# A linear-attention kernel on one core: a semaphore for each producing operation, and a head's projection weights split stream by stream

## The chip, the cores and the metric

The kernel runs on one core of a Trainium2 chip. A core has five engines that are used here. TensorE (PE in the rows) multiplies matrices and writes into PSUM; VectorE (DVE), ScalarE (ACT) and GpSimd (POOL) do elementwise work; SyncE (SP) issues DMAs. Each engine works through an instruction list of its own, in order, and the lists meet only through semaphores: one engine's instruction raises a semaphore when it is done, another engine's instruction waits until the semaphore has reached a value. The metric is the device time of one execution, in microseconds; lower is better.

## The reference

Layer norm, then a gated linear attention with a recurrent state, times the SiLU of a feed-forward network with 4-bit weights, plus the residual. B = 4 sequences of T = 1024 tokens of 256 features, 16 key heads, two value heads for each, head size 128.

```python
xn  = layernorm(x)
qkv = conv4(xn @ W_qkv.T)          # causal, depthwise, 4 taps; split into q, k, v
z   = xn @ W_z.T
beta, decay = sigmoid(xn @ W_b.T), exp(-softplus(xn @ W_a.T + dt_bias) * exp(A_log))
k   = k / max(norm(k), 1e-12)
for t in range(T):                  # for each sequence and head; p = 2 value heads
    delta = (v[t] - k[t] @ state) * beta[t]
    state = state * decay[t] + outer(k[t], delta)
    o[t]  = q[t] @ state
out = (rmsnorm(o) * norm_w * silu(z)) @ W_out.T
y   = x + out * silu(ffn(xn))       # ffn: gate, up, down from 4-bit codes, block scales
```

## The kernel before, in words

`build` runs four parts one after the other: `norm_and_rates` (layer norm, and the decay and beta tables), `feed_forward`, `attention` and `combine` (the last product and the residual). Nearly all of the time is `attention`.

**Stages.** The 4096 tokens (4 sequences of 1024) are cut into 8 spans of 512. For each of the 16 heads the kernel goes over the 8 spans; one head and one span is a stage, 128 in all. A stage consists of chunks of 128 tokens (c = 0 to 3). In a chunk the recurrence is solved in matrix form: a triangular matrix has to be inverted (the levels `lv` 0 to 11 on PE, from 32x32 blocks up: `W5`, `TU5`, `W6` and `U6` are the last four), and then b1 (L901, `state` times key and query), b2 (L910, the inverse times `rhs`) and b3 (L918, L921, the state's update and the output) follow each other, chunk after chunk. Odd and even stages use buffers of their own (`f` = 0 or 1), and `state` is set to zero in each even stage, where a sequence begins.

**The order of the work.** `STEPS`, a list written out by hand, gives the order of all the steps of a stage, and each engine follows it and carries out of each step what is its part. The number beside a step says how many stages it runs ahead: 2 for projections (`proj` K, V0, V1, Q; L809 on PE), taps of the convolution (L1089 on DVE) and key products, 1 for the levels, 0 for the recurrence and the output. So a stage of the program holds work of three stages of the problem. `run` writes the list out for each engine: some stages before the loop, then a loop over heads, in it an inner loop that goes three times over two stages (stages 0 to 5), and two more stages in straight code (6 and 7). In stage 6 the projections of the next head's first span are made.

**Weights.** Each float32 weight block is split into a high and a low part for three fast matmuls in place of a slow one. `w_raw` (128 x 1024: K, Q, V0, V1) is loaded by DMA at the start of the head before; in stage 6, in the step `split` at the head of the list, ACT writes `w_hi` from all of it in one instruction and DVE `w_lo` in one (L1222). PE waits in the step `switch`, once, ahead of the K projection. `z_raw` is split in the same way in stage 7 (step `zsplit`). SP loads the next head's `wo`, `w_raw`, `cw_raw` and `z_raw` in `head_start`, which stands at the start of a head, ahead of stage 0; the statistics `st` and the rows of `decay` are loaded in the steps `stats` and `load`.

**Semaphores.** Each PSUM bank of `PJ`, `TP` and `SC` has a pair of semaphores: `full` is raised by whoever fills it, `free` by whoever empties it, and what is waited for is a count of uses, worked out from the stage's number (`pj`, `tp`, `sc`, `lv`; a stage uses an `SC` bank 11 times). `LV` has one `lv_full` and one `lv_free` for all twelve levels. Each value that is not a constant is worked out in a register where the wait stands. `wait` (L608 in the rows, as it is a helper) makes the instruction; a wait may be a row of its own or sit in the operation that follows.

```python
def wait(eng, s, value):
    value = value + ahead.get(s, 0)
    if not isinstance(value, int) or value > 0:
        eng.wait_ge(s, value)
# b1, chunk c, on PE
if c == 0 and f == 0:
    wait(pe, s_zero, (b + 2) // 2 if isinstance(b, int) else b // 2 + 1)
wait(pe, s_done, CPS * b + c)
for k in range(2):
    wait(pe, free["SC"][k], sc(b, 1 + 2 * c))
```

Of the lines in the rows: L809 projections, L865 and L869 levels, L882 level `W6`, L901 b1, L910 b2, L918 and L921 b3, L929 transposes of `o`; on DVE L1095 `key`, L1132 the last step of a stage's preparation (`compact`), L1161 the memset of `state`, L1164 `sz`, L1189 `o` of a chunk, L1195 `o` times its norm; on ACT L1010 the copies behind level `TU5`, L1035 `delta`, L1043 the squares of `o`; on POOL L766 `krn`, L787 `kdec`, L795 `orn`.

## Time and profile before

| what | value |
|---|---|
| runs | 6704.5, 6675.26, 6685.95 us; median 6685.95 |
| profiled execution | 6672.68 us, of which the span is 6670.9 |
| PE, matmuls | 5524.5 us busy, 83% of the span |
| DVE | 4326.8 us, 65% |
| ACT | 3017.8 us, 45% |
| POOL | 1326.8 us, 20% |
| granted TensorE clock, mean | 0.965 of full speed |

The span is the time from the first to the last recorded instruction; the execution's own time is 1.8 us more. A share of busy time says how full an engine is over the whole; where time is lost is read from single stages. A row of the windows view gives a stretch's ends and length in us, each engine's busy time in it with the number of its instructions, the granted clock (1.00 is full speed), the share of DMA time and GB/s. A row of the timeline gives start and duration in us, engine, line, operation, output<-inputs with their shapes, a count, and in square brackets how long the engine was idle just before and whose result ended that. A row of the groups gives after the count the busy time in us and the mean of one in ns, then the idle time ahead of these instructions and what ended most of it.

### The profile page before, as it was taken

To read this page: it belongs to the slowest core of one execution; us is meant where nothing else is said; L and a number is where in the kernel's file an instruction comes from. 1 tells how busy PE (TensorE), PEld (TensorE's weight loads), DVE (VectorE), ACT (ScalarE), POOL (GpSimd) and SP (SyncE) were. 2 spreads that over 40 slices of the span, in tenths; PEclk is the share of its full clock that TensorE was granted. 3 is DMA by queue.
4 is the path that set the end of the run, shared out by engine and by line. 5 is a ranking of instruction groups with operands and counts; after the bars stand their busy time and mean duration, and the time that the engine had idled before them with its cause. 6 is when DMAs were issued, how large, how long until landed. Compare 5 with 4: busy or idle time off the path is not lost. (4 is left out here: it accounts for less than half of the span.)

```text
span 6670.9 us, 254035 instructions
## 1 busy us (share of the span) xinstructions
PE 5524.5 (83%) x100940; PEld 4280.5 (64%) x100940; DVE 4326.8 (65%) x8448; ACT 3017.8 (45%) x9285; POOL 1326.8 (20%) x1046
## 2 busy tenths in 40 slices
PE   4399878888888888888888888888888888888885
PEld 1278766666666666666666666666666666666664
DVE  6633366666666666666666666766666666666666
ACT  2133344444444444444444544444444444444443
POOL 0000012222222222222222222222222222222221
PEclk7699989999999999999999999999999999999998
DMA  1100000000000000000000000000000000000002
GB/s 44 42 9 6 19 22 16 19 16 22 16 19 16 22 13 16 23 16 19 16 23 16 19 16 22 16 19 16 22 13 15 23 16 19 16 23 16 19 16 83
DMA packets 198331, 136.57 MB, mean 20 GB/s; under 512 B 46497, under 2 KB 180385, under 8 KB 196769
## 3 DMA queue, kind: packets, MB, share of 16 engines
q1 hardware_dynamic: 195040, 115.73, 6.3%
q8 instruction: 918, 15.04, 0.9%
q10 hardware_dynamic: 2176, 4.19, 0.2%
q14 instruction: 197, 1.61, 0.1%
HBM read 108.35 MB, written 11.53 MB: 18 GB/s over the span
## 5 line engine op out<-in xcount | busy, mean ns | idle before, releaser
L1089 DVE SCALAR_TENSOR_TENSOR conv<-raw,cw,conv 128x512 f32<-128x512 f32 x1170 | 869.9, 744 | 20.0 <-ACT conv L972 6.2
L901 PE MATMUL SC<-state,kq 128*128 128x256 f32 x2048 | 580.6, 406 | 151.8 <-DVE o L1189 98.6
L773 POOL TENSOR_TENSOR inv<-u_c,where 128x1024 f32<-128x1024 f32 x129 | 311.2, 2413 | 1837.5 <-DVE u_c L1144 1822.0
L1043 ACT ACTIVATE o_squares<-o 128x128 f32<-128x128 f32 x1024 | 308.1, 301 | 607.0 <-DVE o L1189 607.0
L1183 DVE SCALAR_TENSOR_TENSOR state<-state,st,SC 128x128 f32<-128x128 f32 x1024 | 310.4, 345 | 405.6 <-PE SC L921 405.2
L758 POOL TENSOR_SCALAR_AFFINE_SELECT decay<-decay 128x1024 f32<-128x1024 f32 x130 | 144.4, 1111 | 1934.0 <-DMA decay<-g_rows 1934.0
L1022 ACT ACTIVATE sz<-SC 128x512 f32<-128x512 f32 x256 | 151.4, 598 | 824.7 <-PE SC L809 822.7
L1144 DVE STREAM_TRANSPOSE u_c<-t_c 128x256 f32<-128x256 f32 x516 | 229.7, 445 | 437.2 <-ACT t_c L1004 431.6
L865 PE MATMUL LV<-t_c,off_c 32*32 32x32 f32 x33024 | 420.1, 196 | 107.6 <-issue 92.1
L809 PE MATMUL PJ<-xhi,w_hi 128*128 (+1 forms) x1040 | 454.5, 437 | 61.0 <-DVE w_lo L1222 61.0
L865 PEld LDWEIGHTS LV<-t_c,off_c 32*32 32x32 f32 x33024 | 352.8, 107 | 224.6 <-issue 188.9
L869 PEld LDWEIGHTS LV<-w_c,u_c 32*32 32x32 f32 x33024 | 354.0, 107 | 222.2 <-issue 188.7
L901 PEld LDWEIGHTS SC<-state,kq 128*128 128x128 f32 x2048 | 348.6, 193 | 228.0 <-DVE state L1183 109.2
L869 PE MATMUL LV<-w_c,u_c 32*32 32x32 f32 x33024 | 425.0, 196 | 83.5 <-issue 78.6
L1029 ACT ACTIVATE o_in<-SC,st 128x128 f32<-128x128 f32 x1024 | 319.6, 364 | 331.4 <-PE SC L901 304.5
L937 PE MATMUL SC<-o,wo 128*128 128x512 f32 x1024 | 460.3, 592 | 0.0
L910 PE MATMUL SC<-rhs,inv 128*128 128x128 f32 x2048 | 357.6, 298 | 76.9 <-issue 41.7
L918 PE MATMUL SC<-delta,kdec 128*128 128x128 f32 x2048 | 364.4, 297 | 62.8 <-issue 43.7
L809 PE MATMUL PJ<-xhi,w_lo 128*128 (+1 forms) x1040 | 415.6, 400 | 0.0
L809 PE MATMUL PJ<-xlo,w_hi 128*128 (+1 forms) x1040 | 414.0, 398 | 0.0
L1139 DVE TENSOR_TENSOR w_c<-LV,mask 128x256 f32<-128x256 f32 x516 | 217.7, 422 | 287.8 <-PE LV L865 287.7
L1173 DVE SCALAR_TENSOR_TENSOR rhs<-SC,st,val 128x128 f32<-128x128 f32 x1024 | 309.0, 343 | 99.4 <-PE SC L901 87.6
(168 smaller groups left out, 12719.8 us busy)
## 6 DMA issues: line engine op xcount, KB each, us to landing
decay<-g_rows SPq DMA_DIRECT2D x260, 256.0 KB, 4.2
w_raw<-in_w_kqv SPq DMA_DIRECT2D x17, 512.0 KB, 4.4
z_raw<-in_w_z SPq DMA_DIRECT2D x17, 256.0 KB, 3.7
ffn_gate<-fg SPq DMA_DIRECT2D x8, 512.0 KB, 3.1
wo<-in_w_out SPq DMA_DIRECT2D x16, 256.0 KB, 2.7
xb<-in_xT SPq DMA_DIRECT2D x8, 512.0 KB, 5.2
gb<-ffn_gate SPq DMA_DIRECT2D x8, 512.0 KB, 6.1
out<-gb ACTq DMA_DIRECT2D x8, 512.0 KB, 3.1
```

The lines of the kernel that those rows point to most:

```text
L773: pool.tensor_tensor(inv[f][:].rearrange("q u (k t) -> q u k t", k=BLKS), bc(u_c[:], 2, [P, UNITS, BLKS, BLK]), bc(where[:], 1, [P, UNITS, ...
L809: mm = pe.matmul(bank[:], w[:, par, x, :], src[:, par, at], start=n == 0, stop=n == 5)
L865: mm = pe.matmul(to[blk, u, :], off_c[blk, u, :], t_c[blk, u, :], start=True, stop=True)
L869: mm = pe.matmul(to[blk, u, :], u_c[blk, u, :], w_c[blk, u, :], start=True, stop=True)
L901: pe.matmul(SC[k][:, 0:2 * P], kq[f][:, c, k, :], state[:].rearrange("q p j -> q (p j)"), start=True, stop=True).then_inc(full["SC"][k], 1)
L910: mm = pe.matmul(SC[1][:, (2 + p) * P:(3 + p) * P], inv[f][:, 2 * c + p, :], rhs[:, p, :], start=True, stop=True)
L918: pe.matmul(SC[0][:, p * P:(p + 1) * P], kdec[:, c, p, :], delta[:, p, :], start=True, stop=True)
L937: mm = pe.matmul(SC[par][:], wo[:, p, par, :], og[:, p, :], start=p == 0, stop=p == 1)
L1029: ins = act.activation(o_in[:, p, :], SC[1][:, p * P:(p + 1) * P], ACT.Identity, scale=st[f][:, EG, 2 * c + p:2 * c + p + 1])
L1089: dve.scalar_tensor_tensor(out=to, in0=frm, scalar=cw[:, x, tap:tap + 1], in1=to, op0=ALU.mult, op1=ALU.add)\
L1173: ins = dve.scalar_tensor_tensor(out=rhs[:, p, :], in0=SC[0][:, p * P:(p + 1) * P], scalar=st[f][:, NEGEGP, 2 * c + p:2 * c + p + 1], in1= ...
L1183: ins = dve.scalar_tensor_tensor(out=state[:, p, :], in0=state[:, p, :], scalar=st[f][:, EGC, 2 * c + p:2 * c + p + 1], in1=SC[0][:, p * P ...
```

## The change

`attention` is written anew around the same operations. (1) Each producing operation has a semaphore of its own, for some of them one for each stream, chunk or level. Most are raised once per stage, so that the value waited for is the number of the stage plus a constant (`Index.done`), and the register that holds it is kept for the pair of stages. Each starts at `BEFORE` = 2, so that the first stages need no case of their own. (2) Waits that another wait of the same engine implies are gone: b1 of chunk c > 0 waits for `o_done` alone, b2 for the inverse only at chunk 0; level `W6` waits for `half_done`, which ACT raises behind the first of three copies. (3) `split` is one step for each stream, directly ahead of that stream's projection, and it copies and subtracts 256 columns; `switch` is gone, and each of the four projections has a wait for `wlo_done` of its own. `cw` is copied stream by stream too. (4) The inner loop goes twice over two stages (`LOOPED` = 4), and four stages stand in straight code. (5) `load` stands at the head of the list and no longer at its end; the load of `wo` is a step behind `y` in the last stage of a head, `wo`'s wait stands once per head. (6) `norm_and_rates` and `feed_forward` end with a block in which GpSimd clears their semaphores. The other steps stand in the same order. L608 has become L669 where the register is made, and a wait without a register now has the line of its operation; L809 is L849, L865 to L882 are L872 to L880 and more, L901 is L952, L910 L961, L918 L970, L1222 L1128, L1095 L1149.

```diff
-        (("split",), 0), (("decay",), 2), (("z",), 0), (("switch",), 0), (("proj", K_), 2), (("lv", 0), 1),
+        (("load",), 2), (("decay",), 2), (("z",), 0), (("split", 0), 2), (("proj", K_), 2), (("lv", 0), 1),
         (("kdec",), 0), (("tap", K_, 1), 2), (("lv", 5), 1), (("place",), 1), (("exp", 0), 2), (("b3", 1), 0),
-        (("lv", 6), 1), (("b1", 2), 0), (("zsplit",), 0), (("lv", 7), 1), (("b2", 2), 0), (("proj", V0_), 2),
-        (("tap", K_, 0), 2), (("b3", 2), 0), (("lv", 8), 1), (("b1", 3), 0), (("tap", V0_, 2), 2),
-        (("tap", V0_, 1), 2), (("tap", V0_, 0), 2), (("stats",), 1), (("ktr",), 2), (("b2", 3), 0),
-        (("proj", V1_), 2), (("lv", 9), 1), (("b3", 3), 0), (("tap", V1_, 2), 2), (("lv", 10), 1), (("proj", Q_), 2),
-        (("on",), 0), (("tap", Q_, 2), 2), (("exp", 1), 2), (("kback",), 2), (("tap", Q_, 1), 2),
-        (("tap", Q_, 0), 2), (("oT",), 0), (("tap", V1_, 1), 2), (("lv", 11), 1), (("kk", 0), 2), (("kk", 1), 2),
-        (("qk", 0), 2), (("qk", 1), 2), (("y",), 0), (("tap", V1_, 0), 2), (("load",), 2), (("compact",), 2),
+        (("lv", 6), 1), (("b1", 2), 0), (("zsplit",), 1), (("lv", 7), 1), (("b2", 2), 0), (("split", 2), 2),
+        (("proj", V0_), 2), (("tap", K_, 0), 2), (("b3", 2), 0), (("lv", 8), 1), (("b1", 3), 0),
+        (("tap", V0_, 2), 2), (("tap", V0_, 1), 2), (("tap", V0_, 0), 2), (("stats",), 1), (("ktr",), 2),
+        (("b2", 3), 0), (("split", 3), 2), (("proj", V1_), 2), (("lv", 9), 1), (("b3", 3), 0), (("tap", V1_, 2), 2),
+        (("lv", 10), 1), (("split", 1), 2), (("proj", Q_), 2), (("on",), 0), (("tap", Q_, 2), 2), (("exp", 1), 2),
+        (("kback",), 2), (("tap", Q_, 1), 2), (("tap", Q_, 0), 2), (("oT",), 0), (("tap", V1_, 1), 2),
+        (("lv", 11), 1), (("kk", 0), 2), (("kk", 1), 2), (("qk", 0), 2), (("qk", 1), 2), (("y",), 0), (("wo",), 1),
+        (("tap", V1_, 0), 2), (("compact",), 2),
...
+        class Index:
+
+
+            def __init__(self, eng, base, shift, made):
+                self.eng, self.base, self.shift, self.made = eng, base, shift, made
+
+            def done(self, ago=0, each=1, left=0):
+                n = (self.shift - ago + 1 + BEFORE) * each - left
...
+        TURN = {s[1]: n for n, (s, _) in enumerate(sorted(((s, ahead) for s, ahead in STEPS if s[0] == "split"),
+                                                          key=lambda item: -item[1]))}
+
+        def weights(eng, h, each, left=0):
+            return each - left if h is None else eng.snap(h * each + (2 * each - left))
+
...
+                with eng.Fori(0, LOOPED // 2) as pair:
+                    base = eng.snap(h * HEAD_STAGES + pair * 2)
+                    tok = eng.snap(pair * SEQ)
+                    made = {}
+                    for i in range(2):
+                        go(base, made, i, lambda n: tok + n * SPAN, None, h)
+                base = eng.snap(h * HEAD_STAGES + LOOPED)
+                made = {}
+                for i in range(HEAD_STAGES - LOOPED):
+                    go(base, made, i, lambda n: (LOOPED + n) % HEAD_STAGES * SPAN, LOOPED + i, h)
```

On PE the waits of the levels and of the recurrence (the first lines are those of `lv`, then b1 and b2; the new function `level` is called for `lv`):

```diff
-                        wait(pe, lv_free, LVUSES * a + n)
-                        if n == 0:
-                            wait(pe, compacted, PREP * (a + 1))
-                        elif small(n) and n % 2:
-                            wait(pe, u_done, SMALL * a + (n + 1) // 2)
-                        elif n == TU5:
-                            wait(pe, u_done, SMALL * a + SMALL)
-                        elif n == W6:
-                            wait(pe, placed, 2 * (a + 1))
-                        if not isinstance(a, int):
-                            pe.sem_inc(passed[2], 1)
...
+                def level(n, f, at):
+                    if n == 0:
+                        wait(pe, prep_done, at.done())
+                    elif n == W6:
+                        wait(pe, half_placed, at.done())
+                        wait(pe, half_done, at.done())
+                    else:
+                        if n == 1:
+                            wait(pe, lv_free[U6], at.done(1))
+                        elif n == U6:
+                            wait(pe, lv_free[TU5], at.done())
+                        wait(pe, lv_free[n - 1], at.done())
+                    if not isinstance(at.base, int):
+                        pe.sem_inc(passed[2], 1)
...
-                        if c == 0 and f == 0:
-                            wait(pe, s_zero, (b + 2) // 2 if isinstance(b, int) else b // 2 + 1)
-                        wait(pe, s_done, CPS * b + c)
-                        for k in range(2):
-                            wait(pe, free["SC"][k], sc(b, 1 + 2 * c))
+                        if c:
+                            wait(pe, o_done[c - 1], at.done())
+                        else:
+                            wait(pe, sz_done, at.done())
+                            if f:
+                                wait(pe, s_done[CPS - 1], at.done(1))
+                            else:
+                                wait(pe, s_zero, at.done())
+                        for k, full in ((0, ks_full[c]), (1, qs_full)):
                     elif s[0] == "b2":
                         c = s[1]
-                        wait(pe, free["SC"][0], sc(b, 1 + 2 * c) + 1)
-                        wait(pe, free["SC"][1], sc(b, 1 + 2 * c) + 1)
-                        wait(pe, lv_free, LVUSES * (b + 1))
-                        wait(pe, placed, 2 * (b + 1))
+                        if c == 0:
+                            wait(pe, lv_free[U6], at.done())
+                        wait(pe, rhs_done[c], at.done())
+                        wait(pe, oin_done[c], at.done())
```

The split on ACT (first the new lines, then the old) and on DVE, and PE's wait ahead of a projection:

```diff
+                    if s[0] == "split":
                         x = s[1]
+                        wait(act, w_in, weights(act, h, 16))
+                        wait(act, pj_full, at.done(1, 4, 3 - NTH[x]))
+                        act.activation(w_hi[:, :, x, :], w_raw[:, :, x, :], ACT.Copy).then_inc(whi_done, 1)
...
-                    wait(act, w_in, 16 * h + 32)
-                    wait(act, cw_in, 16 * h + 32)
-                    act.activation(w_hi[:], w_raw[:], ACT.Copy).then_inc(whi_done, 1)
-                    act.activation(cw[:], cw_raw[:], ACT.Copy).then_inc(cw_done, 1)
-                    wait(act, cw_done, h + 2)
...
+                    if s[0] == "split":
+                        x = s[1]
+                        wait(dve, whi_done, weights(dve, h, 4, 3 - TURN[x]))
+                        dve.tensor_tensor(w_lo[:, :, x, :], w_raw[:, :, x, :], w_hi[:, :, x, :].bitcast(F32),
+                                          ALU.subtract).then_inc(wlo_done, 1)
...
-                    wait(dve, whi_done, h + 2)
-                    dve.tensor_tensor(w_lo[:], w_raw[:], w_hi[:].bitcast(F32), ALU.subtract).then_inc(wlo_done, 1)
-                    wait(dve, cw_done, h + 2)
...
+                        if first:
+                            wait(pe, wlo_done, weights(pe, h, 4, 3 - TURN[x]))
```

On ACT `split` waits for `pj_full`, that is until PE has made the same stream's projection of the span before.

PE's list around the first b1 of an even stage (stage 0 of a loop's pair), before, from behind level 0 (L865) to b2:

```order
L608 ISA
L608 ISA [waits s_zero]
L608 REGISTER_ALU [waits s_done]
L901 MATMUL SC<-state,kq 128x256 [waits free_SC0]
L901 MATMUL SC<-state,kq 128x256 [waits free_SC1]
L608 REGISTER_ALU
L608 ISA [waits lv_free]
L869 MATMUL LV<-w_c,u_c 32x32 [waits u_done]
L869 MATMUL LV<-w_c,u_c 32x32 x31
L608 REGISTER_ALU
L608 REGISTER_ALU [waits lv_free,free_SC1,free_SC0]
L910 MATMUL SC<-rhs,inv 128x128 [waits placed]
```

The same place after:

```order
L872 MATMUL LV<-t_c,off_c 32x32 x31
L669 REGISTER_ALU
L952 MATMUL SC<-state,kq 128x256 [waits s_zero,sz_done]
L952 MATMUL SC<-state,kq 128x256
L876 MATMUL LV<-w_c,u_c 32x32 [waits lv_free11,lv_free0]
L876 MATMUL LV<-w_c,u_c 32x32 x31
L961 MATMUL SC<-rhs,inv 128x128 [waits oin_done0,rhs_done0,lv_free11]
L961 MATMUL SC<-rhs,inv 128x128
L872 MATMUL LV<-t_c,off_c 32x32 [waits lv_free1]
L872 MATMUL LV<-t_c,off_c 32x32 x31
```

The matmuls stand in the same order. Level 0 is L872 now (its last 31 matmuls are the first row), and between it and L901 (now L952) three rows of registers and waits have become one; L910 (now L961) had two rows of its own ahead of it and has none.

DVE's list from the last step of stage 5 to the first `sz` of stage 6, before. The branch is that of the inner loop, and the next head's `w_lo` is one row of 1024 columns:

```order
L1132 STREAM_TRANSPOSE t_c<-u_c 128x256 [waits compacted]
L673 REGISTER_ALU
L673 COMPARE_AND_BRANCH
L608 REGISTER_ALU
L1222 TENSOR_TENSOR w_lo<-w_raw,w_hi 128x1024 [waits whi_done]
L608 ISA [waits cw_done]
L608 ISA [waits full_SC1]
L1161 MEMSET state 128x256 [waits s_done]
L608 ISA
L1164 SCALAR_TENSOR_TENSOR sz<-sz,SC 128x512 [waits z_tanh_done]
```

The same place after. The loop's end lies two stages earlier, `state` and `sz` come first, and the row of `w_lo` (K's) has 256 columns:

```order
L1186 STREAM_TRANSPOSE t_c<-u_c 128x256 [waits u0_done]
L669 REGISTER_ALU
L1213 MEMSET state 128x256 [waits s_done3,qs_full]
L1216 SCALAR_TENSOR_TENSOR sz<-sz,SC 128x512 [waits th_done0]
L1216 SCALAR_TENSOR_TENSOR sz<-sz,SC 128x512 [waits th_done1]
L669 ISA
L1128 TENSOR_TENSOR w_lo<-w_raw,w_hi 128x2x128 [waits whi_done]
L1191 TENSOR_TENSOR w_c<-LV,mask 128x256 [waits lv_full0]
```

Further on in stage 6, DVE's list from chunk 3's `rhs` to that chunk's `o`, after; L1128 here is the subtraction for V1, behind `key` and ahead of the state's update. Before, this row was not there:

```order
L1227 SCALAR_TENSOR_TENSOR rhs<-SC,st,val 128x128 [waits ks_full3]
L1227 SCALAR_TENSOR_TENSOR rhs<-SC,st,val 128x128
L1143 SCALAR_TENSOR_TENSOR conv<-raw,cw,conv 128x512 [waits pj_free2]
L1143 SCALAR_TENSOR_TENSOR conv<-raw,cw,conv 128x512 [waits conv_step2] x2
L1149 TENSOR_TENSOR key<-TP,krn 128x512 [waits kdec_done,krn_done]
L669 REGISTER_ALU
L1128 TENSOR_TENSOR w_lo<-w_raw,w_hi 128x2x128 [waits whi_done]
L1242 SCALAR_TENSOR_TENSOR state<-state,st,SC 128x128 [waits s_done2,so_full3]
L1242 SCALAR_TENSOR_TENSOR state<-state,st,SC 128x128
L1247 TENSOR_TENSOR o<-o_in,SC 128x256
```

The subtraction for V0 stands further up, behind the level 7 transpose, the one for Q behind `w_half` (L1206), both directly ahead of their projections in the list of steps.

## Rows read from the trace of the kernel before

**Rows 1.** The page, section 1: busy time, share of the span and instructions.

```profile
PE 5524.5 (83%) x100940; PEld 4280.5 (64%) x100940; DVE 4326.8 (65%) x8448; ACT 3017.8 (45%) x9285; POOL 1326.8 (20%) x1046
```

**Rows 2.** Windows: stages 0, 1, 2, 5, 6 of head 7; stage 6 of head 5.

```profile
3394.80:3442.50 47.70, 39.56 (x764) 31.09 (x764) 29.92 (x62) 21.36 (x69) 10.17 (x8) 0.93 0.13 37
3442.50:3484.90 42.40, 37.63 (x765) 29.14 (x764) 29.86 (x61) 21.25 (x69) 10.18 (x8) 1.00 0.06 16
3484.90:3529.00 44.10, 38.14 (x765) 29.34 (x765) 30.30 (x62) 21.59 (x69) 10.17 (x8) 1.00 0.06 15
...
3616.50:3659.40 42.90, 37.53 (x766) 29.32 (x765) 29.93 (x61) 21.25 (x69) 10.19 (x8) 1.00 0.06 15
3659.40:3705.00 45.60, 37.27 (x765) 29.18 (x764) 31.40 (x63) 22.30 (x71) 10.18 (x8) 1.00 0.05 14
...
2945.50:2993.40 47.90, 39.91 (x765) 30.92 (x764) 31.44 (x63) 22.30 (x71) 10.34 (x8) 0.93 0.05 14
```

**Rows 3.** Line L608, PE's sequencer: count, ns least/median/most, from and to.

```profile
L608 PEldq ALU_OP  x4496: 32/32/37, 891.2 to 6608.3; - x196
L608 PEldq EVENT_SEMAPHORE  x2511: 51/51/3052, 832.3 to 6609.4; - x194
```

**Rows 4.** Timeline, head 7, stage 6: ahead of chunk 2's L901, and of L929.

```profile
3679.94 0.41 DVE L1189 TENSOR_TENSOR o<-o_in,SC 128x256 f32<-128x256 f32 x1
3680.50 1.10 PE L901 MATMUL SC<-state,kq 128*128 128x256 f32 x4 [0.53 <-DVE o L1189]
...
3696.41 1.23 DVE L1195 TENSOR_TENSOR o<-o,orn 128x1024 f32<-128x1024 f32 x1 [1.22 <-POOL orn L795]
3697.69 1.09 PE L929 MATMUL SC<-ident,o 128*128 128x128 f32 x8 [1.21 <-DVE o L1195]
```

**Rows 5.** Timeline, the same stage: V1's projection to level `W6`.

```profile
3688.95 0.47 PE L809 MATMUL PJ<-xhi,w_hi 128*128 128x512 f32 x1
...
3690.71 1.04 POOL L766 TENSOR_TENSOR krn<-ksq,minus_half 128x4 f32<-128x4 f32 x1 [0.35 <-POOL ksq L763]
3691.78 0.69 DVE L1095 TENSOR_TENSOR key<-TP,krn 128x512 f32<-128x512 f32 x1 [1.51 <-POOL krn L766]
3692.44 0.76 ACT L1010 ACTIVATE inv<-LV 32x256 f32<-32x256 f32 x2
3692.95 0.41 DVE L1189 TENSOR_TENSOR o<-o_in,SC 128x256 f32<-128x256 f32 x1
3693.34 1.11 PE L882 MATMUL LV<-t_half,off 64*64 64x64 f32 x16 [1.04 <-ACT inv L1010]
3693.48 0.31 ACT L1043 ACTIVATE o_squares<-o 128x128 f32<-128x128 f32 x1 [0.28 <-DVE o L1189]
```

**Rows 6.** Line L673, the inner loop's branch, PE's sequencer.

```profile
L673 PEldq COMPARE_BRANCH  x48: 82/3354/3944, 977.2 to 6520.1; - x48
```

**Rows 7.** Timeline, head 7, stage 0: the head's first memset to chunk 0's b3.

```profile
3401.92 0.27 DVE L1161 MEMSET state<- 128x256 f32 x1 [3.41 <-issue]
3402.79 1.29 PE L901 MATMUL SC<-state,kq 128*128 128x256 f32 x4 [2.92 <-DVE sz L1164]
...
3408.03 1.22 PE L918 MATMUL SC<-delta,kdec 128*128 128x128 f32 x4 [0.77 <-POOL kdec L787]
```

**Rows 8.** Timeline, head 7, stage 6: the split and the K projection.

```profile
3663.41 0.45 DVE L1132 STREAM_TRANSPOSE t_c<-u_c 128x256 f32<-128x256 f32 x1
...
3663.88 1.23 DVE L1222 TENSOR_TENSOR w_lo<-w_raw,w_hi 128x1024 fp32r<-128x1024 f32 x1
3665.24 0.49 PE L809 MATMUL PJ<-xhi,w_hi 128*128 128x512 f32 x1 [2.75 <-DVE w_lo L1222]
3665.29 1.22 DVE L1164 SCALAR_TENSOR_TENSOR sz<-sz,SC 128x512 f32<-128x512 f32 x2
```

**Rows 9.** Groups by line: the subtraction for `z_lo`, 512 columns.

```profile
L1218 DVE TENSOR_TENSOR z_lo<-z_raw,z_hi 128x512 fp32r<-128x512 f32 x17 | 11.8, 693 | 28.3 <-ACT z_hi L1054 28.3
```

**Rows 10.** Timeline, the same stage 6: V0's projection and chunk 2's `delta`.

```profile
3682.92 0.48 PE L809 MATMUL PJ<-xhi,w_hi 128*128 128x512 f32 x1
3683.20 0.39 ACT L1035 ACTIVATE delta<-SC 128x256 f32<-128x256 f32 x1 [0.41 <-PE SC L910]
```

690 lines of the change are left out of this document (354 added, 336 removed).

## The prediction, made before the changed kernel had run

> **What bounds the kernel now.** I began with the page: TensorE's matmuls fill 83% of the span, no other engine more than 65% [rows 1]. The program's 128 stages (16 heads, 8 stages each) take almost all of it, so I read one head (7, counted from 0) stage by stage in the windows view. An undisturbed stage (1 and 5) lasts 42.4 and 42.9 us, stage 2, behind a backward jump of the two-stage loop, 44.1, the head's first 47.7, and stage 6, in which the next head's weights are split, 45.6 [rows 2]. The reader is to see that from stage 1 to stage 6 PE is busy for 37.3 to 38.1 us whatever the length: lengths differ by what PE waits. A wait is worth what it holds PE back, so I then read the timeline of these stages for PE's gaps and for the engine that ended each.
>
> **Fewer register and wait instructions.** In the built programs the looped pair of stages has 824 matmul instructions on PE before and after. Beside them stand 163 that set registers, wait, signal or branch before, and 72 after, and in the straight code 148 for two stages before and 112 for four after. Over a head that is 637 against 256, some 48 per stage fewer, at 32 ns for a register sum and 51 for a wait [rows 3]: 1.5 to 2.4 us of PE's sequencer a stage. Most of it lies beside matmuls already queued. What shows is the time from a release to a start. With one wait at the head of a step it is 0.05 us (`o` ends at 3697.64, L929 starts at 3697.69); where several waits and sums stand between it is 0.15 (`o` ends at 3680.35, L901 starts at 3680.50) [rows 4], and 0.12 for ACT's squares behind an `o` (3693.36 to 3693.48) [rows 5]. L901 now has one wait where it had three; I give it 0.09 back, `state` and the squares 0.05 each, L910 and `o_in` together 0.07. In a stage that touches L901 of chunk 3 (0.14) and of chunk 2 (0.12), L910 of chunk 3 (0.07) and of chunk 0 (0.08), matmuls behind a projection or a level (0.09), and the chain to `oT` (0.2): 0.7 us, an estimate from these latencies. Times 128 is 90 us. It could be nothing (PE then waits for the slower of two engines) and could be 1.9 us a stage, 240 in all; I take 90, as the measured latencies give it.
>
> One wait goes that looks large and pays nothing. Level `W6` (L882) is kept waiting 1.04 us until ACT has made two `inv` copies, 0.76 us together; afterwards only the `t_half` copy ahead of them has to be done. But behind it stands L929, which waits 1.21 us for `o`, by way of ACT's squares, POOL's two powers and DVE's product, and this chain starts from chunk 3's b3, ahead of `W6` [rows 4, 5]. PE reaches L929 earlier by 0.76 and waits there longer by 0.76: 0 us. If the chain were shorter by more than my 0.2, up to 0.76 would come free, within the upper bound.
>
> **Fewer jumps.** The loop runs twice per head, over stages 0 to 3, where it ran three times, over 0 to 5, so 16 taken jumps fall away. A taken jump holds PE's sequencer for 3.35 us [rows 6]; PE works off its queue meanwhile, and what remains shows in stage 2: 44.1 against a mean of 42.65 in stages 1 and 5 [rows 2]. Of these 1.45 us 0.27 is the memset of `state` [rows 7], which only even stages have, so 1.2 x 16 = 19 us (0 to 28).
> The Trainium skill ("Advanced Engine Details and Errata", Control Flow Timing) gives a compare-and-branch about 108 ns. By it 16 jumps would be 2 us and the sum below 17 higher. PE's row here disagrees by a factor of 30.
>
> At the head's own jump DVE stands idle for 3.41 us before its memset, and PE 2.92 behind it [rows 7]. That jump stays, and DVE's code for a head stays as long (493 instructions in the built program before, 489 after). I cost it at 0.
>
> **SP's order.** In a head's first stage POOL's `decay` waits for a DMA that SP issues after four weight loads and the statistics; `kdec` follows it, and PE waits 0.77 us for that at L918 [rows 7]. With "load" ahead of "stats" one DMA and two waits leave SP's path, and four short waits come in. I take 0.5 us x 16 = 8 (0 to 12).
>
> **Weights split stream by stream.** This costs. Before, DVE subtracts all 1024 columns at once (1.23 us), ahead of the memset and the two `sz` products. PE waits 2.75 us and goes on at 3665.24 [rows 8]. For 256 columns: 512 take 0.69 and 1024 take 1.23, so 0.42 by the straight line [rows 8, 9]; ACT's copy I take as 0.4 likewise.
> K: DVE's order is now transpose (ends 3663.86), memset 0.27, products 1.22, subtraction 0.42: 3665.8, and PE goes on 0.6 later than before. The first b1 then no longer waits for `sz`: +0.3 net.
> V0: its copy stands behind ACT's `delta` (ends 3683.59), so 3684.0 and with the subtraction 3684.5, PE at 3684.6; the projection started at 3682.92 [rows 10]: +1.7, and chunk 2's b3 stands behind it.
> V1: its subtraction stands on DVE behind `key`, and `key` waits for POOL's `krn`. `key` ends at 3692.47, the subtraction at 3692.9, PE at 3693.0; the projection started at 3688.95 [rows 5]: +4.1. Level 9 and chunk 3's b3, with which the chain to `oT` starts, are behind it.
> Q: `w_half` and the subtraction delay it by about 0.8, which the wait before L929 swallows: 0.
> TensorE's clock: in head 5 the mean granted clock of stage 6 was 0.93 and it took 47.9 us; in head 7 it was 1.00 and 45.6 [rows 2]. A stall of 4 us at V1 should bring one more drop to the lower of the two levels; I take 1.3 us, half of what that stretch cost in head 5.
> Sum 0.3 + 1.7 + 4.1 + 1.3 = 7.4, less 0.1 where loading of PE's instructions catches up: 7.3 x 16 = 117 us. Bounds: 4 us per head (no drop, half of V0 hidden), 64; and 10.5 (two drops), 168.
>
> **The ends.** Two blocks that clear semaphores with a barrier each, an estimate of 2 us each, and splits one by one in the lead-in, 3: +7 (2 to 20). The `cw` copies lie in ACT's idle time; ACT is 45% busy [rows 1].
>
> **Sum.** -90 - 19 - 8 + 117 + 7 = +7 us on the profiled execution's own 6672.7 (1.8 of it outside the span): 6680. The median of the runs shown is 13.3 higher, so 6693. The measurement tells no change up to 0.5%, 33 us.
>
> **Rivals.**
> (1) Faster. PE's sequencer is the bottleneck more often than its gaps say: 1.5 us a stage instead of 0.7, 192 us. For it: 637 against 256. Against it: the 0.05 us behind a release where one wait stands. -192 - 19 - 8 + 117 + 7 = -95: 6591 on the median's scale. The same side comes out if only V1 is cheap, because `key` comes early (its chain holds waits of 0.35 and more on POOL [rows 5]) and no drop follows: 3.5 x 16 = 56 less than the forecast, 6637.
> (2) Slower. The split decides: V0, V1 and Q stall PE one after the other in stage 6, two stalls bring a low stretch, and the stage costs 10.5 us more. With 0.3 us gained per ordinary stage it decides from (38 + 33 + 16) / 16 = 5.4 us per head on; at 10.5 the sum is -38 - 19 - 4 + 168 + 7 = +114: 6800; with 0.7 per stage it is +62: 6748. For it: the place of `w_lo` behind `key`. Against it: nothing in a row shows Q's delay passing L929's wait.
> (3) The change does little: control work and jumps are hidden, and V1's stall is swallowed downstream. -20 + 40: 6706.
>
> **Numbers.** Forecast together with (3) 0.45, own range 6653 to 6719; rival (1) 0.32; rival (2) 0.23. The range of 8 in 10 takes in most of both: 6585 to 6765. Faster 0.32, same 0.45, slower 0.23.
>
> **What would show it.** Stage 6 of a head at 51 to 54 us, with PE idle about 4 us before V1's projection until DVE's `w_lo`, and about 1.5 us before V0's. Stages 4 and 5 within 0.5 us of each other, near 42.5; stage 2 near 43.4. L882's wait below 0.4 us and L929's near 1.8. L901 0.05 us behind `o`. Wrong would be stage 6 under 48 (the split is hidden), ordinary stages under 41.5 (control instructions were worth more), or no idle 3.4 us of DVE at the head's jump.

## The result: 3.9% slower

The changed kernel takes 6946.06 us (median of 4 runs, 6941.65 to 6948.59) where the kernel before took 6685.95: a ratio of 1.0385, with an interval of 1.0362 to 1.0409, or 260 us more. I had forecast 6693 us, with 6765 as the upper end.

Section 1 of the page, of the changed kernel (it answers to [rows 1]):

```profile
PE 5729.2 (83%) x100940; PEld 4470.7 (64%) x100940; DVE 4380.3 (63%) x8499; ACT 3002.2 (43%) x9387; POOL 1350.2 (19%) x1046
```

PE does the same 100940 matmuls and is busy for 205 us longer. That says more than any wait: the matmuls themselves became slower. The windows view of the whole attention, from the first z projection to the last stage, first of before and then of after (columns as in [rows 2]; the number behind POOL is the granted clock):

```profile
890.70:6569.00 5678.30, 4850.94 (x97030) 3764.08 (x97028) 3851.96 (x7844) 2740.62 (x8810) 1294.59 (x1016) 0.99 0.07 18
```

```profile
903.20:6836.60 5933.40, 5051.98 (x97031) 3951.49 (x97029) 3904.82 (x7893) 2724.58 (x8906) 1317.11 (x1016) 0.94 0.07 17
```

Of 255 us more, 201 are PE's busy time, at a granted clock of 0.94 where it was 0.99; 54 are waiting. (The two profiled executions differ by 273 us: the first z projection also starts 12.5 us later, and what follows the last stage's start is 5.7 us longer.) The same view of head 7's stages 1, 2, 5 and 6, and of stage 6 of head 4, after:

```profile
3584.62:3627.95 43.33, 37.80 (x766) 29.34 (x765) 29.81 (x61) 21.17 (x69) 10.40 (x8) 1.00 0.06 15
3627.95:3672.57 44.62, 38.62 (x766) 30.32 (x765) 30.05 (x62) 21.24 (x69) 10.36 (x8) 0.96 0.06 14
3757.88:3800.64 42.76, 37.42 (x765) 29.45 (x764) 29.81 (x61) 21.14 (x69) 10.33 (x8) 1.00 0.07 15
3800.64:3857.13 56.49, 42.28 (x766) 32.45 (x765) 34.69 (x66) 22.72 (x77) 10.37 (x8) 0.91 0.05 12
2668.64:2731.23 62.59, 46.82 (x765) 36.02 (x765) 35.17 (x66) 22.72 (x77) 10.53 (x8) 0.81 0.04 11
```

Against [rows 2] the reader is to see two things. Stage 6 has grown from 45.6 us to 56.5 in head 7 and to 62.6 in head 4, and the two differ mostly by PE's busy time (42.28 and 46.82) and clock (0.91 and 0.81), and by only 1.6 us in what PE waits. And stage 2 shows a granted clock of 0.96 where it had 1.00. As a mean over the first 15 heads, with the borders at the first z matmul of each stage, stage 6 went from 46.97 to 60.17 us (PE's busy time up by 6.5, its waits by 6.7), which makes 211 us for 16 heads. In the other seven stages together the busy time went up by 6.2 us per head and the waits down by 3.4, which makes 46 us.

Where PE waits in stage 6, in head 7's timeline: the four projections K, V0, V1 and Q, and between them DVE's subtraction for V0 and for V1.

```profile
3806.80 0.50 PE L849 MATMUL PJ<-xhi,w_hi 128*128 128x512 f32 x1 [3.01 <-DVE w_lo L1128]
...
3825.25 2.24 DVE L1128 TENSOR_TENSOR w_lo<-w_raw,w_hi 128x256 fp32r<-128x256 f32 x1 [0.66 <-ACT w_hi L1009]
3827.54 0.50 PE L849 MATMUL PJ<-xhi,w_hi 128*128 128x512 f32 x1 [3.05 <-DVE w_lo L1128]
...
3838.30 0.42 DVE L1128 TENSOR_TENSOR w_lo<-w_raw,w_hi 128x256 fp32r<-128x256 f32 x1
3838.77 0.79 PE L849 MATMUL PJ<-xhi,w_hi 128*128 128x512 f32 x1 [3.60 <-DVE w_lo L1128]
...
3846.43 0.50 PE L849 MATMUL PJ<-xhi,w_hi 128*128 128x512 f32 x1 [1.58 <-DVE w_lo L1128]
3848.78 1.09 PE L980 MATMUL SC<-ident,o 128*128 128x128 f32 x8 [0.26 <-DVE o L1253]
```

And the two waits that the new wait of `W6` trades against each other, in head 7's stage 1 (they answer to L882 and L929 in [rows 4, 5]):

```profile
3615.32 1.11 PE L889 MATMUL LV<-t_half,off 64*64 64x64 f32 x16 [0.23 <-issue]
3620.32 1.09 PE L980 MATMUL SC<-ident,o 128*128 128x128 f32 x8 [1.87 <-DVE o L1253]
```

0.23 and 1.87 where it was 1.04 and 1.21: as forecast, PE gains nothing. What I did not see is that one wait of 1.9 us is not the same as two of about 1.1.

### The profile page after: what moved, and what is told of

It is laid out like the page before. It is cut to its first block and busy times, and to the rows that moved or that the text cites. A ratio compares the mean times of both kernels' runs of the same rounds, so it can differ in the third digit from the quotient of the medians.

```text
span 6944.2 us, 238645 instructions
## 1 busy us (share of the span) xinstructions
PE 5729.2 (83%) x100940; PEld 4470.7 (64%) x100940; DVE 4380.3 (63%) x8499; ACT 3002.2 (43%) x9387; POOL 1350.2 (19%) x1046
## 5 line engine op out<-in xcount | busy, mean ns | idle before, releaser
L1143 DVE SCALAR_TENSOR_TENSOR conv<-raw,cw,conv 128x512 f32<-128x512 f32 x1170 | 886.9, 758 | 26.8 <-ACT conv L1033 13.0
L952 PE MATMUL SC<-state,kq 128*128 128x256 f32 x2048 | 597.2, 416 | 164.5 <-DVE sz L1216 112.2
L811 POOL TENSOR_TENSOR inv<-u_c,where 128x1024 f32<-128x1024 f32 x129 | 325.1, 2520 | 1771.7 <-DVE u_c L1196 1607.5
L849 PE MATMUL PJ<-xhi,w_hi 128*128 128x512 f32 (+1 forms) x1040 | 474.4, 456 | 211.5 <-DVE w_lo L1128 211.5
L872 PE MATMUL LV<-t_c,off_c 32*32 32x32 f32 x33024 | 439.6, 196 | 163.0 <-issue 150.1
L872 PEld LDWEIGHTS LV<-t_c,off_c 32*32 32x32 f32 x33024 | 361.8, 108 | 293.3 <-issue 254.9
L952 PEld LDWEIGHTS SC<-state,kq 128*128 128x128 f32 x2048 | 361.9, 197 | 228.9 <-DVE sz L1216 124.7
L988 PE MATMUL SC<-o,wo 128*128 128x512 f32 x1024 | 479.4, 612 | 0.0
L961 PE MATMUL SC<-rhs,inv 128*128 128x128 f32 x2048 | 369.8, 305 | 88.4 <-ACT o_in L1089 72.2
L849 PE MATMUL PJ<-xhi,w_lo 128*128 128x512 f32 (+1 forms) x1040 | 435.8, 419 | 0.0
L849 PE MATMUL PJ<-xlo,w_hi 128*128 128x512 f32 (+1 forms) x1040 | 432.9, 416 | 0.0
L876 PE MATMUL LV<-w_c,u_c 32*32 32x32 f32 x33024 | 403.8, 196 | 21.2 <-issue 18.5
L849 PEld LDWEIGHTS PJ<-xhi,w_hi 128*128 128x128 f32 x1040 | 208.8, 201 | 266.4 <-DVE w_lo L1128 211.3
```

Of the source, the lines that this page charges most:

```text
L811: pool.tensor_tensor(inv[f][:].rearrange("q u (k t) -> q u k t", k=BLKS), bc(u_c[:], 2, [P, UNITS, BLKS, BLK]), bc(where[:], 1, [P, UNITS, ...
L849: mm = pe.matmul(bank[:], w[:, par, x, :], src[:, par, at], start=n == 0, stop=n == 5)
L872: mm = pe.matmul(to[blk, u, :], off_c[blk, u, :], t_c[blk, u, :], start=True, stop=True)
L876: mm = pe.matmul(to[blk, u, :], u_c[blk, u, :], w_c[blk, u, :], start=True, stop=True)
L952: pe.matmul(SC[k][:, 0:2 * P], kq[f][:, c, k, :], state[:].rearrange("q p j -> q (p j)"), start=True, stop=True).then_inc(full, 1)
L961: mm = pe.matmul(SC[1][:, (2 + p) * P:(3 + p) * P], inv[f][:, 2 * c + p, :], rhs[:, p, :], start=True, stop=True)
```

## The experiments

Two theories stood after the result. A: all of the loss comes from the split, by its stalls and the low clock that they bring, in stage 6 and behind it. B: the low clock in the other stages comes from the rest of the change, the one long wait above all. All ratios are to the kernel before, run on the same chip beside the kernel in question, and times are compared by these ratios: the kernel before itself took 6686 to 6735 us (medians) on the chips used. A busy time from another chip's trace is uncertain by about that 0.7%. The ranges expected in us belong to the 6686 us of the first chip.

### The split and `W6`'s wait, each undone alone

**Splits first.** The four split steps at the head of the list:

```diff
-        (("load",), 2), (("decay",), 2), (("z",), 0), (("split", 0), 2), (("proj", K_), 2), (("lv", 0), 1),
+        (("load",), 2), (("split", 0), 2), (("split", 2), 2), (("split", 3), 2), (("split", 1), 2), (("decay",), 2),
+        (("z",), 0), (("proj", K_), 2), (("lv", 0), 1),
...
```

> The changed kernel, with its four split steps moved together to the head of the list, ahead of the z projection (the place of the one split before). Theory A: the four stalls of stage 6 and the low clock that comes with them, in stage 6 and in the stages behind it, are all of the loss inside the stages. Then stage 6 falls from 60.2 to about 47 us, PE's busy time from 5091 to about 4890 us over the 128 stages, and the time from 6946 to 6690 to 6710. Theory B: the low clock in stages 0 to 5 and 7 (busy time up by 6.0 us per head there) comes from the rest of the change, such as the one wait of 1.86 us ahead of the transposes of o in place of two of 1.0 and 1.2. Then only stage 6's 13 us per head go, and the time is 6735 to 6790.

Measured: 0.9973 (0.9954 to 0.9992), which is below both ranges (as ratios 1.0006 to 1.0036 for A, 1.0073 to 1.0155 for B) and nearer to A's. So the time alone does not decide. Stage 6 falls to 46.1 us, so its part of both theories holds, but the clock in the other stages does not come back: the whole attention has

```profile
891.40:6583.40 5692.00, 4928.24 (x97031) 3858.97 (x97029) 3854.12 (x7892) 2731.33 (x8906) 1319.82 (x1016) 0.96 0.07 18
```

with 4928 us of busy time and not the 4850 of before, at 0.96 and not 0.99. Theory A fails here by the clock; that the time fell under both ranges comes from shorter waits (764 us in this stretch, 827 before the change).

**Splits early.** K's ahead of the z projection, the others directly behind it.

> The changed kernel with K's split directly ahead of the z projection and the other three directly behind it, ahead of the K projection in the list, where DVE now waits 3.2 us for level 0. K's subtraction (0.42 us) then stands ahead of the memset and of the sz products, as the whole one did before. Theory A: no stall but K's, which is 0.8 us shorter than before the change: stage 6 at 46 us, 6680 to 6700. Theory B: 6725 to 6780. If the three subtractions delay level 0 or the first rhs, stage 6 is over 48.

Measured: 0.9982 (0.9957 to 1.0006), stage 6 at 48.1 us: the three subtractions do delay level 0's product on DVE, and PE waits 1.5 us for it at level 1. By stage 6 the list's head is the better place; the two ratios do not tell them apart.

**`W6` waits for three copies again.**

```diff
-                        wait(pe, half_placed, at.done())
-                        wait(pe, half_done, at.done())
+                        wait(pe, lv_free[TU5], at.done())
```

> The changed kernel with level W6 again waiting for all three copies of ACT (lv_free of TU5) in place of the first alone. Theory A: PE waits 1.0 and 1.2 us at two places in place of 1.86 at one, and the time is 6946 within 15 us. Theory B: the two shorter waits keep the clock up in the ordinary stages: 6850 to 6900.

Measured: 1.0205 (1.0164 to 1.0246), 1.8% better than the change by an edit of one wait. The attention of this kernel, and in a fence of their own its two waits in the view that groups by line (busy time and mean ns, then the idle time ahead):

```profile
904.90:6762.80 5857.90, 4929.72 (x97031) 3857.36 (x97029) 3905.57 (x7892) 2724.15 (x8906) 1317.30 (x1016) 0.96 0.07 17
```

```profile
L888 PE MATMUL LV<-t_half,off 64*64 64x64 f32 x2064 | 149.1, 224 | 127.7 <-ACT inv L1070 127.7
L979 PE MATMUL SC<-ident,o 128*128 128x128 f32 x1024 | 140.8, 281 | 116.2 <-DVE o L1252 116.2
```

The same two lines of the changed kernel:

```profile
L889 PE MATMUL LV<-t_half,off 64*64 64x64 f32 x2064 | 148.7, 224 | 28.3 <-issue 26.8 <-ACT t_half L1068 1.4
L980 PE MATMUL SC<-ident,o 128*128 128x128 f32 x1024 | 149.3, 292 | 211.2 <-DVE o L1253 211.2
```

The sums of waiting are 244 and 239 us, the same within 5. The kernel in which they stand as two waits a stage has 122 us less busy time (and 47 us more waiting in the whole stretch). Theory B holds in its direction, and by more than it said: its 6850 to 6900 us are ratios of 1.025 to 1.032.

### Each part alone, in the kernel before

**The split alone.** The kernel before with `split` and `switch` as steps for each stream at the changed kernel's places.

> The kernel before with one part of the change alone: the split stream by stream at the changed kernel's places, PE waiting ahead of each projection. cw is still copied at once, in K's step. Theory A: the whole loss comes with it, stage 6 at 60 us and some low clock in the others: 6686 + 16 x 13 to 16 x 19, so 6895 to 6990. Theory B: only stage 6's part, 6895, and PE's busy time in the other stages as before (267 us per head).

Measured: 1.0366 (1.0330 to 1.0403), or 245 us, in theory A's range (1.031 to 1.046). Stage 6 takes 61.5 us and makes most of it; the clock in stages 1 to 5 stays nearly as it was (PE's busy time in these stages is 37.7 to 38.4 us, 37.5 to 38.2 before).

**`W6`'s wait alone.** The kernel before with

```diff
-                        wait(pe, lv_free, LVUSES * a + n)
+                        if n != W6:
+                            wait(pe, lv_free, LVUSES * a + n)
...
+                            wait(pe, half_done, a + 1)
```

and ACT raising `half_done` behind its first copy.

> The kernel before with one part of the change alone: W6 waits for ACT's first copy (t_half) in place of all three. Theory B': PE's two waits of 1.0 and 1.2 us become one of about 2 us, nothing is gained from the wait itself, and TensorE's clock falls in the ordinary stages: 1.010 to 1.020 of the time before. Theory C: 0.998 to 1.002.

Measured: 1.0348 (1.0322 to 1.0374), twice what I expected, and with the split as it was before the change. The timeline of one stage:

```profile
1013.53 1.11 PE L885 MATMUL LV<-t_half,off 64*64 64x64 f32 x16 [0.23 <-issue]
1018.70 1.09 PE L932 MATMUL SC<-ident,o 128*128 128x128 f32 x8 [2.03 <-DVE o L1199]
```

And the whole attention of it:

```profile
885.90:6830.30 5944.40, 5083.64 (x97030) 3949.95 (x97029) 3875.70 (x7844) 2740.15 (x8810) 1301.14 (x1016) 0.94 0.07 17
```

An edit that lets PE start a level 0.8 us sooner slows the kernel by 3.5%, with 233 us more of busy time and the clock at 0.94.

### Is it the length of PE's wait?

The kernel of the last run, with work put into PE's wait: matmuls of the identity by itself into a part of SC1 that nobody reads. They change no result.

```diff
                     elif s[0] == "oT":
+                        for _ in range(8):
+                            pe.matmul(SC[1][:, 0:P], ident[:], ident[:], start=True, stop=True)
                         wait(pe, on_done, b + 1)
```

> The kernel before with W6 waiting for the first copy (as in the run that cost 3.5%), and with eight matmuls more, identity by identity into a region of SC1 that nobody reads, ahead of PE's wait for the normed o (1.1 us of work in the wait of 2.03 us; they change no result). Theory B'': TensorE's clock falls because PE stands still for 2.03 us in one piece; with 1.1 us of it filled PE starts no later, waits 0.9 us, and the clock stays up: 0.995 to 1.005 of the time before, stages 1 to 5 with a busy time of 37.5 us plus the 1.1. Rival D: the clock falls for something else that W6's earlier start does, for instance more work in a short time ahead of it: the ratio stays at 1.03 to 1.04.

Measured: 1.0091 (1.0072 to 1.0110), between the two expectations and nearer to the first. The eight are 16 instructions and 1.95 us, more than I had reckoned, and PE's wait behind them is 0.24 us:

```profile
1017.29 1.95 PE L929 MATMUL SC<-ident 128*128 128x128 f32 x16
1019.48 1.09 PE L934 MATMUL SC<-ident,o 128*128 128x128 f32 x8 [0.24 <-DVE o L1201]
```

And the whole attention of it:

```profile
888.70:6687.90 5799.20, 5124.10 (x99062) 4032.51 (x99060) 3852.69 (x7844) 2741.52 (x8810) 1294.88 (x1016) 0.98 0.07 18
```

Work that nobody needs made the kernel 2.5% faster, and the clock is at 0.98. With half of it, and a wait of 1.14 us left:

> The kernel before with W6 waiting for the first copy (1.0348), and four of the filling matmuls (8 instructions, 0.9 us) ahead of the wait for the normed o, where eight gave 1.0091. If the clock follows the length of PE's one wait (2.03 us; 0.2 with eight), 1.1 us is as short as the waits of the kernel before and the clock stays up: 1.000 to 1.006, with the stall inside the levels at 1.3 us. If it takes a full filling, the ratio is 1.015 to 1.03.

```profile
1014.13 1.06 PE L929 MATMUL SC<-ident 128*128 128x128 f32 x8
1016.32 1.09 PE L934 MATMUL SC<-ident,o 128*128 128x128 f32 x8 [1.14 <-DVE o L1201]
```

And the whole attention of it:

```profile
888.60:6662.70 5774.10, 5007.59 (x98047) 3919.99 (x98045) 3850.59 (x7844) 2740.10 (x8810) 1295.02 (x1016) 0.98 0.07 18
```

Measured: 1.0095 (1.0077 to 1.0112), again between the two expectations, with the clock at 0.98. A wait of 1.14 us is as good for the clock as one of 0.24. What stays, 0.9%, is not settled. The stalls inside the groups of L868, the first line of the levels, for which the profile names no releaser, are 2.2 and 2.0 us in the odd stages 1 to 5 with four and with eight (0.7 before, 1.3 with `W6`'s wait alone). The added instructions may be their cause, but this was not tried. These stalls are not what holds the clock down in the kernel with `W6`'s wait alone: they are longer in the filled kernels, and there the clock is back.

### What is left of the change

**Both undone.** Splits first and `W6`'s old wait.

> The changed kernel with both edits that gained: the four splits at the head of the list, and level W6 waiting for all three copies. Its rest is what the change does besides (a semaphore per operation, fewer waits on PE, the loop over four stages, the place of load). Theory B': W6's shorter wait costs by the clock whatever the split is, so the gains add: 0.9973 x (1.0205 / 1.0385) = 0.980 of the time before, with PE's busy time at 37.4 to 37.7 us in stages 1 to 5 and stage 6 at 45 to 46 us. Theory C: W6's wait matters only next to stage 6's stalls, and with the splits in place nothing more is gained: 0.997.

Measured: 0.9812 (0.9790 to 0.9834). The two gains add, and what is left of the change makes the kernel 1.9%, some 126 us, faster than before. Part of that is the place of K's split: PE waits 1.6 us ahead of the K projection here and 2.7 before, 1.2 us a head or 19 us.

```profile
889.70:6505.20 5615.50, 4811.66 (x97030) 3772.31 (x97028) 3849.61 (x7892) 2725.96 (x8906) 1318.87 (x1016) 0.99 0.07 18
```

**The jumps.** The same with `LOOPED = 6`:

> As the kernel with the splits first and W6's old wait, with the inner loop over six stages as before the change (three turns of two, and two stages in straight code). If the jumps are worth what stages 2 and 4 show (44.5 against 43.1 before, 43.2 and 42.8 in the run with W6's old wait), it is 1.2 to 1.7 us per head and jump slower at one jump more per head, 20 to 30 us or 0.3 to 0.4%, all of it in stage 4. If stage 2 and 4 gained by something else, it is within 8 us.

Measured: 0.9782 (0.9755 to 0.9809), faster by 0.3% where I expected 0.3 to 0.4% slower. Stages 2 and 4, both behind a jump here, take 42.9 and 42.8 us; before they took 44.5 and 44.6. Their 1.5 us was a stall inside L869's groups (1.5 us in stages 2 and 4 before, 0.05 here), which a jump alone does not bring. Nor do control instructions by their number: with 48 more a stage (the next run) it stays away, 0.03 us. It is gone in every kernel with the rewritten waits; which part of the rewriting took it away was not tried.

**Control instructions.** The same with one semaphore increment more behind each of PE's waits, 96 for two stages:

```diff
             eng.wait_ge(s, value)
+            if not isinstance(value, int) and eng in control:
+                eng.sem_inc(passed[2], 1)
```

> The kernel with the splits first, W6's old wait and the loop over six stages (0.9782), with one semaphore increment that nobody waits for behind each of PE's waits: 96 for two stages, 48 a stage, as many control instructions as the change removed (977 PE instructions in the looped pair, 987 before the change). If they were worth the 0.7 us a stage that I predicted, it is 90 us slower, 0.991 to 0.993. If they lie beside queued matmuls, 0.978 to 0.981. If what they cost is PE's instructions arriving late, it shows in stages 2 and 4 as waits inside one level of about 1.5 us, and costs 3 us per head, 48 us: 0.985.

Measured: 1.0244 (1.0223 to 1.0265). The added instructions in PE's sequencer, and the attention without them and with them:

```profile
L673 PEldq EVENT_SEMAPHORE  x6720: 51/51/51, 889.5 to 6837.0; - x198
```

```profile
894.20:6471.70 5577.50, 4790.49 (x97030) 3753.80 (x97028) 3848.64 (x7892) 2726.20 (x8906) 1318.58 (x1016) 0.99 0.07 18
```

```profile
892.00:6794.40 5902.40, 4954.34 (x97030) 3860.95 (x97029) 3865.29 (x7892) 2730.65 (x8906) 1310.54 (x1016) 0.97 0.07 17
```

None of the three expectations covers this. 325 us over 6720 increments is 48 ns each, where one takes 51, or 2.5 us a stage for 48 of them, not the 0.7 that I had worked out for as many. But they do not simply stand on the path with their duration: half of it (164 us) is busy time at a lower clock, about a quarter is longer stalls inside groups of matmuls (5.3 us a head), and only the last quarter PE's waits ahead of its steps (5.0 us a head). The clock fell although no regular wait is long, 1.2 us at `W6` and less ahead of the transposes of `o`:

```profile
L984 PE MATMUL SC<-ident,o 128*128 128x128 f32 x1024 | 154.1, 300 | 76.6 <-DVE o L1257 76.0
L893 PE MATMUL LV<-t_half,off 64*64 64x64 f32 x2064 | 152.0, 227 | 158.4 <-ACT inv L1075 158.4
```

Those instructions that the change removed were mostly register sums of 32 ns, and did not all stand behind a wait.

**`sz`.** In the kernel with both undone, a semaphore for each of the two products, so that b1 of chunk 0 starts behind the first again.

> As the kernel with the splits first and W6's old wait, with a semaphore for each of the two products sz, so that b1's first matmul of chunk 0 waits for the first and its second for the second, as before the change. In head 7's first stage b1 started 0.7 us behind the first product's start before and 1.3 us after. Expected: that 0.6 us in stage 0 and up to 0.3 in the others, 0.6 + 7 x 0.15 = 1.6 us per head, 26 us or 0.4% faster than without. If rhs and o_in wait for the second matmul anyway, 0 to 5 us.

Measured: 0.9801 (0.9776 to 0.9826) against 0.9812; the difference of 0.1% is inside the intervals, and nearer to the 0 to 5 us than to the 26. In the trace b1's wait is shorter, 3.3 us in stage 0 for 3.7, and 0.6 and 0.5 less in stages 2 and 4.

**The best of it.** Splits first, `W6`'s old wait, `LOOPED = 6` and the two `sz` semaphores:

> The changed kernel with the splits first, W6's old wait, the loop over six stages, and a semaphore for each sz product. If the last two add, 0.9782 - 0.0011 = 0.977 of the time before; if the loop's gain of 0.3% was the layout of PE's code, which the sz waits move again, 0.977 to 0.982.

Measured: 0.9763 (0.9742 to 0.9783): 2.4% faster than the kernel before and 6% faster than the changed one. The same with the change's wait at `W6` and the filler:

> As the one above, but with the change's own wait at W6 (first copy alone), and the eight filling matmuls ahead of the wait for the normed o. Theory B'': the filler undoes what the one long wait does to the clock, 0.975 to 0.980. Rival D: the clock falls all the same, 0.993 to 1.00, as in the run with the splits first.

Measured: 0.9819 (0.9800 to 0.9839), between the two expectations and nearer to the first: the filler brings most of the clock back (0.98), but to have two short waits is better than to fill a long one.

### The stalls of V1 and V0

Both on the changed kernel with `W6`'s old wait (1.0205). First V1's split moved from behind `key` to behind level 8:

> The changed kernel with W6's old wait (1.0205 of the time before), and V1's split moved forward, from behind key to behind level 8's step, ahead of chunk 3's b1. If V1's stall comes from the subtraction standing behind key, which waits for krn, PE's wait of 3.0 us ahead of V1's projection goes, and with it some of the low clock in stage 6: 3 to 4.5 us per head, 1.010 to 1.013. If PE is held there by something else (the chain to chunk 3's b3), the wait moves behind the projection and the ratio stays at 1.018 to 1.021.

Measured: 1.0107 (1.0088 to 1.0126). The wait ahead of V1's projection is gone, and stage 6 takes 56.4 us where it took 61.4. Then V0's, to behind `kdec`, where GpSimd does not yet place `inv`:

> The changed kernel with W6's old wait (1.0205), and V0's split moved forward to behind kdec, so that DVE subtracts before GpSimd's placing of inv starts. If the 2.24 us of the subtraction are the wait for GpSimd's instruction, the operation takes 0.42 us there (or up to 1.9 where it meets kdec), PE's wait of 3.06 us ahead of V0's projection goes, and it is 3 to 4.5 us per head faster, 1.010 to 1.013. If fp32r output or the operands make it slow, it is 2.2 us wherever it stands and some wait stays.

Measured: 1.0111 (1.0094 to 1.0128). The wait ahead of V0's projection is gone, and stage 6 takes 56.1 us. In the changed kernel DVE's subtraction and GpSimd's product run side by side; in this one they don't:

```profile
3824.86 2.34 POOL L811 TENSOR_TENSOR inv<-u_c,where 128x1024 f32<-128x1024 f32 x1 [15.07 <-DVE u_c L1196]
```

```profile
3723.96 0.43 DVE L1127 TENSOR_TENSOR w_lo<-w_raw,w_hi 128x256 fp32r<-128x256 f32 x1 [0.27 <-ACT w_hi L1008]
3730.59 2.59 POOL L811 TENSOR_TENSOR inv<-u_c,where 128x1024 f32<-128x1024 f32 x1 [18.60 <-DVE u_c L1195]
```

The subtraction takes 0.43 us alone and 2.24 beside GpSimd: there it ends at 3827.49, 0.3 us behind GpSimd's product (3827.20), as if it had begun about then. In all 16 heads the subtraction ends 0.28 us behind that product, whether it takes 1.9 or 2.4 us. The Trainium skill ("SBUF — State Buffer", SBUF: two separate sides) says that VectorE, with two inputs from SBUF, and GpSimd take a shared port pair as an exclusive lock, and that the loser waits for the whole instruction. The trace agrees: 2.24 us is the 1.95 that were left of GpSimd's 2.34 and then 0.29, somewhat less than the 0.43 alone.

## Why the prediction was wrong, point by point

**Two steps failed: the clock term of the split, and the "0 us" for `W6`'s wait.** Undone one after the other, they are worth 4.1% (275 us, forecast 117) and 1.6% (108 us, forecast 0); what is left is -126 us, where the other terms said -110. That gives 257 us for a measured 260, and names where 250 of the missing 253 us went.

**`W6`'s wait.** I followed the wait from L882 to L929 and found that it only moves there; the traces say so too (0.23 and 1.87 us for 1.04 and 1.21). I priced it by time waited and gave the clock no thought. It cost 1.8% in the changed kernel, 1.6% with the splits in place, and 3.5% alone in the kernel before. The cost goes with the number of ordinary stages that show a low stretch (the table at the end): 25 more of 80 for the 1.8%, 25 more for the 1.6% and 53 more for the 3.5%. The long wait is 2.03 us in the last case and 1.86 in the others; whether that makes the difference was not tried.

**The clock term of the split.** It was mis-sized. The stalls were nearly right: 3.35, 1.7 and 4.1 us forecast for K, V0 and V1, 3.01, 3.05 and 3.60 measured in head 7, and Q's delay (1.58) is swallowed by the wait before L980, which falls from 1.87 to 0.26. For V0 I had missed the shared port. PE's waits in stage 6 grew by 6.7 us, against a sum of 6.1. But for the clock I took 1.3 us, one drop, from a pair of stages in a kernel that has few stalls; it was 6.5 us of busy time. The split cost 245 to 275 us and not 117. My upper bound, two drops, was no bound: four stalls in one stage kept the clock low for much of it. Rival (2) named this mechanism, and at 10.5 us a head it was still too cheap; the stage grew by 13.2.

**The other terms were near in their sum, in part by luck.** The jumps (-19), SP's order (-8), the control instructions (-90) and the ends (+7) came to -110 us; the kernel with both faults undone is 126 us faster than before, of which 19 are K's split, in none of these terms. The latency was read rightly: where PE waits for `o` ahead of b1, b1 starts 0.06 us behind it and no longer 0.15. The jumps were wrong: two more stages in straight code lose 0.3%, and the 1.45 us read as a jump's cost in [rows 2] was a stall inside a level. The size of the control term was never measured by itself; adding as many instructions again cost 325 us. SP's order shows in the trace: chunk 0's b3 waits 0.2 us in a head's first stage where it waited 1.0, the 12 us that were the upper end. The ends were mis-sized: the first z projection starts 12.5 us later (903.2 for 890.7), more than the 7 for both. It starts at 891.4 and 889.7 in the two kernels with the splits first and at 904.9 with `W6`'s wait alone undone, so nearly all of this is the splits one by one in the lead-in, not the blocks that clear semaphores.

**The first b1.** I wrote that it no longer waits for `sz`. The opposite holds: `sz_done` is raised behind both products, where b1's first matmul had needed one. As a mean over the heads, b1's wait grew from 2.9 to 4.1 us in stage 0, in part by DVE's longer idle time, and from 0.2 and 0.1 to 0.9 and 0.7 us in stages 2 and 4. Head 7's first stage in the changed kernel:

```profile
3542.22 0.27 DVE L1213 MEMSET state<- 128x256 f32 x1 [4.06 <-issue]
3542.41 1.22 DVE L1216 SCALAR_TENSOR_TENSOR sz<-sz,SC 128x512 f32<-128x512 f32 x2
3543.69 2.08 PE L952 MATMUL SC<-state,kq 128*128 128x256 f32 x4 [4.63 <-DVE sz L1216]
```

b1 starts 1.47 us behind the memset's start, where in [rows 7] it was 0.87. DVE's jump stayed, as forecast, and was 0.65 us longer here.

**What I said would show it.** Stage 6 was to be 51 to 54 us, and was 56.1 to 63.0. L882's wait did fall under 0.4 and L929's was near 1.8. Stage 2 was to be near 43.4 and is 45.0. Stages 4 and 5 near 42.5 are found in single heads only (42.76 for stage 5 of head 7); their means are 43.7 and 43.8.

## What to carry to other kernels

Do not price an edit by PE's waits alone: where TensorE is the bound, one that merges two waits into one can cost more than either is worth, and the granted clock and PE's busy time of the same matmuls, before and after, tell it at once. The longest wait is a first thing to look at, not a rule: the kernel with more control instructions lost its clock without a long one. A step that one stream needs should stand where its engine is idle and where the engine that shares its port is too, not directly ahead of its use. And control instructions behind PE's waits are not free: here each of 51 ns cost 48, half of it by the clock.

## What the runs showed of the hardware

Of the 80 stages at positions 1 to 5 of a head, so many show a stretch at the lower of TensorE's two levels (1.2 GHz, where 2.4 is full speed), by the granted clock in each trace:

| kernel | PE's longest regular wait in a stage, us | stages with a low stretch |
|---|---|---|
| before | 1.2 | 3 |
| before, split stream by stream | 1.2 | 15 |
| before, `W6` waits for the first copy | 2.03 | 56 |
| the same, four filling matmuls | 1.14 | 21 |
| the same, eight | 0.6 | 18 |
| changed | 1.86 | 36 |
| changed, splits first | 1.86 | 33 |
| changed, splits early | 1.86 | 45 |
| changed, `W6`'s old wait | 1.05 | 11 |
| changed, both (splits first) | 1.06 | 8 |
| the same, `LOOPED = 6` | 1.06 | 4 |
| the same, more control instructions | 1.2 | 37 |
| best, `W6` waits for the first copy, eight filling matmuls | 0.4 | 22 |

The longest regular wait is the mean over the heads of the longest that stands in each ordinary stage; the stalls inside a level's group come at varying places and may be what is left in the filled kernels. Within a pair of kernels that differ only in `W6`'s wait, the longer wait always has the more low stages (3 and 56, 11 and 36, 8 and 33). Over all rows the longest wait does not order them: 1.2 us stands beside 3, 15 and 37. What decides there is not shown.

Two more things were new to me: that a kernel can be made faster by matmuls that nobody reads (1.0348 to 1.0091), and that a subtraction of 256 columns can take 2.24 us in place of 0.43 for no reason in its own engine.
